# Graph attention and a routed expert layer: expert counts by bf16 products at the end, result rows grouped by partition, tiles transposed back after fewer merges, and the usual path first behind the guard's branch

## The diff under test

The count per expert is no longer kept up batch by batch. A batch takes its first slots from three bf16 rows whose sum is the constant first slot, and adds the one-hot rows of every earlier tile by matmuls; what does not depend on the batch's own tile is put ahead of the wait for it. After attention 22 matmuls count all choices for the guard. The router's bias is split into three bf16 parts, made by GpSimd. Batches, scatters and load groups are cut anew, the loads of expert rows go to two queues, two more normalisations go from GpSimd to VectorE, and the filler matmuls ahead of the last tile's transposes go. The place of a token in the result buffer is p * 11 + t in place of t * 128 + p, so that the tiles of one partition lie side by side, and the final loads and adds are in four groups. A tile of merged columns is transposed back as soon as its own columns are merged. In every engine but GpSimd the usual path stands in the If and the general one in the Else; VectorE's two bodies change places likewise.

```diff
-        first_slot = sb("first_slot", [1, E])
-        next_slot = sb("next_slot", [1, 2, E])
+        first_slot = sb("first_slot", [1, 3, E], BF16)
+        bias_parts = sb("bias_parts", [1, 3, E], BF16)
+        bias_rest = sb("bias_rest", [1, E])
...
-        SUMS = [(0, 5), (5, NT - 1), (NT - 1, NT)]
+        SUMS = [(0, 4), (4, 8), (8, NT - 1), (NT - 1, NT)]
...
-        BATCHES = ((0, 2), (2, 4)) + tuple((v, v + 1) for v in range(4, NT))
+        CONSTANTS = 14
+
+        BATCHES = ((0, 2), (2, 4), (4, 6)) + tuple((v, v + 1) for v in range(6, NT))
         PLACE_AT = {v1 + 2: b for b, (v0, v1) in enumerate(BATCHES)}
 
-        SCATTER_FIRST = {10: (6,)}
-        SCATTER_AT = {5: (0, 1), 7: (2, 3), 8: (4,), 9: (5,), 10: (7,), 11: (8,), 12: (9,), 13: (10,)}
-        ON_DVE = 8
-
-        GROUPS = ((0, 3), (3, 9), (9, 18), (18, MT))
+        SCATTER_AT = {5: (0, 1), 7: (2, 3), 9: (4, 5), 10: (6, 7), 11: (8,), 12: (9,), 13: (10,)}
+        ON_DVE = 6
+
+        GROUPS = ((0, 2), (2, 6), (6, 15), (15, MT))
         META_AT = {1: 0, 5: 1, 11: 2, 19: 3}
...
+        def merges_for(m):
+
+            j = last_pair_of(m)
+            return 2 * j + (1 if P * (m + 1) - PAIR * j <= TOP else 2)
+
         def back_at(e):
 
-            return sum(2 * last_pair_of(m) + 4 <= e for m in range(MT))
+            return sum(merges_for(m) + 2 <= e for m in range(MT))
...
-        batch_counts = rank_bank[0:1, 2 * E:3 * E]
+        all_counts = o_bank[0][0:1, 2 * D:2 * D + E]
...
-            for g, (m0, m1) in enumerate(GROUPS):
+            for g in (0, 2):
+                m0, m1 = GROUPS[g]
...
-            with sp.If(general > 0):
+            with sp.If(general < 1):
+                for j in range(WPAIRS, JP):
+                    sp.wait_ge(y_ps, 2 * (j - WPAIRS) + 2)
+                    load_weights(j % WPAIRS, 2 * j)
+                for i in range(OUTS):
+                    sp.wait_ge(y_out[i], 16 * MT // OUTS)
+                for g, (t0, t1) in enumerate(SUMS):
+                    n = rows_of(t0)
+                    sp.dma_start(y2[0:n, 0, t0:t1, :], y_dram[0:NP, :].rearrange("(p t) d -> p t d", p=P)[0:n, t0:t1, :]
+                                 ).then_inc(y2_in[g], 16)
...
-            for slots in (first_slot[:, :], next_slot[:, 0, :]):
-                by_pair = slots.rearrange("o (j k) -> o j k", k=2)
-                pool.iota(by_pair[:, :, 0], [[PAIR, JP]], base=0, channel_multiplier=0,
+            for k, (even, odd, base) in enumerate(((P, -P, -P), (PAIR - P, P - PAIR, P - PAIR), (0, 0, 1))):
+                by_pair = first_slot[:, k, :].rearrange("o (j k) -> o j k", k=2)
+                pool.iota(by_pair[:, :, 0], [[even, JP]], base=0, channel_multiplier=0,
                           allow_small_or_imprecise_dtypes=True).then_inc(const_made, 1)
-                pool.iota(by_pair[:, :, 1], [[-PAIR, JP]], base=1 - PAIR, channel_multiplier=0,
+                pool.iota(by_pair[:, :, 1], [[odd, JP]], base=base, channel_multiplier=0,
                           allow_small_or_imprecise_dtypes=True).then_inc(const_made, 1)
+            pool.wait_ge(small_in, 16 * LOADS)
+            link(pool.tensor_copy(bias_parts[:, 0, :], br_row[:, :]))
+            link(pool.tensor_tensor(bias_rest[:, :], br_row[:, :], bias_parts[:, 0, :], ALU.subtract))
+            link(pool.tensor_copy(bias_parts[:, 1, :], bias_rest[:, :]))
+            pool.tensor_tensor(bias_parts[:, 2, :], bias_rest[:, :], bias_parts[:, 1, :], ALU.subtract).then_inc(const_made, 1)
...
-            pool.iota(rows2[:, :, TOK], [[P, NT]], base=NP, channel_multiplier=1,
+            pool.iota(rows2[:, :, TOK], [[1, NT]], base=NP, channel_multiplier=NT,
...
-                for v in SCATTER_FIRST.get(t, ()):
-                    scatter(v)
...
+            act.wait_ge(scattered, 16 * 2 * NT)
+            for g in (1, 3):
+                m0, m1 = GROUPS[g]
+                act.dma_start(xg[:, m0:m1, :], padded[m0 * P:m1 * P, :].rearrange("(m p) c -> p m c", p=P)
+                              ).then_inc(xg_in[g], 16)
...
+            def first_slots(g):
+                for k in range(3):
+                    pe.matmul(signed_slots[:, g, :], ones_bf[0:1, :], first_slot[:, k, :], start=(k == 0), stop=False)
+
+            def ranks_ahead(b):
 
                 v0, v1 = BATCHES[b]
                 if b == 0:
                     pe.wait_ge(const_made, CONSTANTS)
-                needs(pe, rank_read, 2 * b)
+                needs(pe, rank_read, b)
+                first_slots(0)
+                for u in range(v0):
+                    for k in range(2):
+                        pe.matmul(signed_slots[:, 0, :], ones_bf[:, :], oh[:, u, k, :], start=False, stop=False)
+
+            def ranks(b):
+
+                v0, v1 = BATCHES[b]
+                pe.wait_ge(oh_ready, b + 1)
                 for v in range(v0, v1):
-                    pe.matmul(signed_slots[:, v - v0, :], ones_f[0:1, :], next_slot[:, b % 2, :], start=True, stop=False)
-                    if v == v0:
-                        pe.wait_ge(oh_ready, b + 1)
-                    for u in range(v0, v):
-                        pe.matmul(signed_slots[:, v - v0, :], ones_bf[:, :], oh[:, u, 0, :], start=False, stop=False)
-                        pe.matmul(signed_slots[:, v - v0, :], ones_bf[:, :], oh[:, u, 1, :], start=False, stop=False)
+                    if v > v0:
+                        first_slots(v - v0)
+                        for u in range(v):
+                            for k in range(2):
+                                pe.matmul(signed_slots[:, v - v0, :], ones_bf[:, :], oh[:, u, k, :], start=False, stop=False)
                     pe.matmul(signed_slots[:, v - v0, :], before[:, :], oh[:, v, 0, :], start=False, stop=False)
-                    pe.matmul(signed_slots[:, v - v0, :], before[:, :], oh[:, v, 1, :], start=False, stop=True)
-                for v in range(v0, v1):
-                    pe.matmul(batch_counts, ones_bf[:, 0:1], oh[:, v, 0, :], start=(v == v0), stop=False)
-                    last = pe.matmul(batch_counts, ones_bf[:, 0:1], oh[:, v, 1, :], start=False, stop=(v == v1 - 1))
+                    last = pe.matmul(signed_slots[:, v - v0, :], before[:, :], oh[:, v, 1, :], start=False, stop=True)
                 last.then_inc(rank_ps, 1)
+
+            def count_all():
+                for v in range(NT):
+                    for k in range(2):
+                        last = pe.matmul(all_counts, ones_bf[:, 0:1], oh[:, v, k, :], start=(v == 0 and k == 0),
+                                         stop=(v == NT - 1 and k == 1))
+                last.then_inc(counts_ps, 1)
...
-                        if t == NT - 1:
-                            keep_clock(pt_bank[0], 10)
...
+                def logits_ahead():
+
+                    m = rows_of(t - 2)
                     if t == 2:
                         pe.wait_ge(bT_ready, 2)
+                        pe.wait_ge(const_made, CONSTANTS)
                     needs(pe, top_ready, t - 2)
-                    pe.matmul(c_bank[0:m, 0:E], ones_f[0:1, 0:m], br_row[:, :], start=True, stop=False)
+                    for k in range(3):
+                        pe.matmul(c_bank[0:m, 0:E], ones_bf[0:1, 0:m], bias_parts[:, k, :], start=(k == 0), stop=False)
...
+                    transpose_p(0)
+                    transpose_p(1)
+                    if has(t - 2):
+                        row_transposed()
+                    transpose_p(2)
+                    weigh(0)
+                    if t in PLACE_AT:
+                        ranks_ahead(PLACE_AT[t])
+                    weigh(1)
+                    if t in PLACE_AT:
+                        ranks(PLACE_AT[t])
+                    if has(t - 2):
+                        logits_ahead()
+                        logits_of_tile()
                     weigh(2)
+                elif t >= NT:
+                    ranks_ahead(PLACE_AT[t])
+                    if has(t - 2):
+                        row_transposed()
+                    ranks(PLACE_AT[t])
+                    if has(t - 2):
+                        logits_ahead()
+                        logits_of_tile()
 
             attention_steps(step)
+            count_all()
...
-                pe.wait_ge(yT_ready, 2 * last_pair_of(m) + 2)
+                pe.wait_ge(yT_ready, merges_for(m))
...
-            with pe.If(general > 0):
+            with pe.If(general < 1):
+                keep_clock(y_bank[1], 14)
...
-                dve.tensor_tensor(next_slot[:, (b + 1) % 2, :], next_slot[:, b % 2, :], batch_counts, ALU.add).then_inc(rank_read, 1)
...
-                if has(t - 1) and ON_DVE <= t - 1 < NT - 1:
+                if ON_DVE <= t - 1 < NT - 2:
...
+                if t == NT - 1:
+                    normalised(NT - 2, q)
...
-            link(dve.tensor_tensor(counts[:, :], next_slot[:, len(BATCHES) % 2, :], first_slot[:, :], ALU.subtract))
+            dve.wait_ge(counts_ps, 1)
```

(97 more changed lines are left out.)

## The program it belongs to

```
def reference(x, adj, a, Wr, br, W1, b1, W2, b2):
    # adj: 1354 x 1354, 0 or 1; x: 1354 x 128
    h = layernorm(x)
    e = leaky_relu(h @ a[:128] + (h @ a[128:]).T, 0.2)
    x = x + softmax(where(adj > 0, e, -9e15), axis=1) @ h
    xf = layernorm(x)                          # 64 experts, 128 -> 256 -> 128
    topk_logits, topk_idx = top_k(xf @ Wr + br, 2)
    gates = softmax(topk_logits)
    combine = zeros((T, 64)).at[arange(T)[:, None], topk_idx].add(gates)
    for e in range(64):
        out = out + combine[:, e:e+1] * (relu(xf @ W1[e] + b1[e]) @ W2[e] + b2[e])
    return x + out
```

## Where the time went without the edit

| | |
|---|---|
| time, median of 3 runs | 186.45 us (186.24 to 187.65) |
| the profiled execution's own time / span | 186.39 us / 184.6 us |
| PE busy | 147.3 us (80%) |
| DVE busy | 133.5 us (72%) |
| POOL busy | 92.7 us (50%) |
| ACT busy | 74.4 us (40%) |

### Its profile

How to read it: one execution, slowest core, us unless ns; L and a number is a source line. 1 busy time by engine, 2 the same in 40 slices (tenths; PEclk the granted TensorE clock), 3 DMA queues, 4 the chain that set the end, 5 groups by cost and what they waited for, 6 DMA issues and landing times.

```text
span 184.6 us, 3590 instructions
## 1 busy us (share of the span) xinstructions
PE 147.3 (80%) x1141; PEld 126.5 (69%) x1143; DVE 133.5 (72%) x475; ACT 74.4 (40%) x152; POOL 92.7 (50%) x104
## 2 busy tenths in 40 slices
PE   7598598999997999996129999999999999991000
PEld 2153488978886988784015998989999999991000
DVE  4777999799998898657500988898778888880061
ACT  0138998886785764400001233233333233222000
POOL 2560009586789888747720054464546556456000
PEclk9969999999999999996558999999999999998555
DMA  4999997956556996101117999998996001101483
GB/s 123 299 395 417 356 325 238 297 161 211 178 146 186 312 337 205 43 17 44 44 27 198 300 326 302 268 294 271 300 292 216 31 28 44 46 28 43 140 218 107
DMA packets 40355, 36.06 MB, mean 195 GB/s; under 512 B 2824, under 2 KB 37680, under 8 KB 40334
## 3 DMA queue, kind: packets, MB, share of 16 engines
q1 hardware_dynamic: 36368, 31.10, 55.8%
q0 software_dynamic: 1984, 3.81, 6.1%
q10 hardware_dynamic: 1982, 0.89, 1.9%
HBM read 28.84 MB, written 6.94 MB: 194 GB/s over the span
## 4 chain that ended last, share of the span: by engine, by line
PE 48%; DVE 17%; POOL 14%; issue 8%; DMA 8%; ACT 1%; DVEq 0%; ACTq 0%; SPq 0%; POOLq 0%
PE bank L725 14%; PE bank L735 13%; POOL padded_rows L456 6%; PE bank L677 5%; PE bank L605 4%; POOL rows L470 4%; POOL rstd L466 4%; DMA pT<-expert_rows 3%; DMA x_sb<-in_x_dram 3%; DVE low L905 3%; DVE soft L881 2%; PE bank L743 2%; PE bank L714 2%; DVE hidden L977 2%; PE bank L614 1%
## 5 line engine op out<-in xcount | busy, mean ns | idle before, releaser
L488 POOL DMA_INDIRECT expert_rows<-relu_s,dst_i x36 | 34.5, 958 | 42.1 <-ACT relu_s L568 39.9
L977 DVE TENSOR_SCALAR hidden<-bank,b1T 128x96 f32<-128x96 f32 x128 | 34.6, 312 | 17.3 <-PE bank L725 16.1
L735 PE MATMUL bank<-hidden,w_ring 128*128 128x96 f32 x256 | 38.9, 275 | 0.0
L725 PE MATMUL bank<-pT,w_ring 128*128 128x96 f32 x256 | 37.8, 271 | 0.8 <-DVE hidden L977 0.5
L725 PEld LDWEIGHTS bank<-pT,w_ring 128*128 128x128 f32 x256 | 33.6, 192 | 1.8 <-issue 1.7
L735 PEld LDWEIGHTS bank<-hidden,w_ring 128*128 128x128 f32 x256 | 33.6, 192 | 0.0
L677 PE MATMUL bank<-hx,pT 128*128 128x129 f32 (+1 forms) x242 | 31.5, 279 | 1.1 <-ACT pT L538 1.1
L677 PEld LDWEIGHTS bank<-hx,pT 128*128 128x128 f32 (+1 forms) x242 | 28.4, 187 | 2.5 <-ACT pT L538 2.0
L456 POOL DMA_INDIRECT padded_rows<-rows x22 | 24.5, 1115 | 8.8 <-issue 5.3
L568 ACT ACTIVATE relu_s<-bank,gate 128x128 f32<-128x128 f32 x36 | 12.8, 366 | 26.7 <-PE bank L743 26.7
L560 ACT COPY pT<-bank 128x128 f32<-128x128 f32 x36 | 9.1, 265 | 32.3 <-PE bank L714 32.3
(11 more groups left out here) (111 smaller groups left out, 177.2 us busy)
## 6 DMA issues: line engine op xcount, KB each, us to landing
w_ring<-in_L_ffn_W_dram SPq DMA_DIRECT2D x64, 256.0 KB, 4.7
adj_sb<-in_adj_dram SPq DMA_DIRECT2D x10, 677.0 KB, 6.1
padded_rows<-w_ring SPq DMA_DIRECT2D x1, 2394.0 KB, 16.0
adj_sb<-padded_rows SPq DMA_DIRECT2D x1, 1197.0 KB, 10.3
pT<-expert_rows SPq DMA_DIRECT2D x2, 320.0 KB, 5.1
pT<-expert_rows ACTq DMA_DIRECT2D x2, 320.0 KB, 5.6
out_dram<-x SPq DMA_DIRECT2D x2, 320.0 KB
adj_sb<-padded_rows SPq DMA_DIRECT2D x1, 598.5 KB, 5.5
```

Source lines behind the costliest of these rows:

```text
L488: pool.indirect_dma_start(y_dram, bass.IndirectOffsetOnAxis(ap=dst_i[:, m:m + 1], axis=0), y_rows[:, m % OUTS, :], None).then_inc(y_out[m ...
L725: last = pe.matmul(h_bank[k][:, c * CAP:(c + 1) * CAP], w1_ring[:, s, c * P:(c + 1) * P], xT[:, at:at + CAP], start=True, stop=True)
L735: last = pe.matmul(y_bank[k][:, 0:CAP], w2_ring[:, s, c, :], hidden[:, e % 4, c, 0:CAP], start=(c == 0), stop=(c == HC - 1))
L977: dve.tensor_scalar(hidden[:, e % 4, c, 0:CAP], h_bank[e % 2][:, c * CAP:(c + 1) * CAP], b1T[:, c, e:e + 1], 0.0, ALU.add, ALU.max).then_i ...
```

## On the chip

New time over old: 1.013, so slower.

| | before | after |
|---|---|---|
| time, median | 187.05 us (6 runs, 186.24 to 188.15) | 190.18 us (6 runs, 188.95 to 190.48) |
| ratio to before, 95% interval | | 1.013 (1.008 to 1.018) |
| profiled execution's time / span | 186.39 / 184.6 us | 188.95 / 187.2 us |

The change made the kernel about 1.3% slower by the ratio, 3.13 us by the medians. First the forty slices of the page after, to be laid beside those of before.

The account below looks back on a forecast made before the run. TensorE was taken as bound by unchanged matmuls through the experts, so gains come from the gap before them, the tail and attention: 186.45 - 2.3 - 2.4 - 0.5 = 181.25 us. Predicted 181.2 us, range 178.2 to 184.6.

Parts of the forecast that it names:

- Attention: In attention, two normalisations leave GpSimd and cheaper bias products offset repeated one-hot products: 0.5 us gained.
- The scatter chain: Between attention and experts, the chain of row scatters should move earlier by about 2 us; net gain of this gap 2.3 us.
- the reciprocal deviation of tile 9: In the scatters after attention, rstd of tile 9 no longer waits behind two scatters; part of the about 2 us.
- The branch: After the guard's flag, the fall-through side shortens TensorE's 4.82 us without work by 2 to 3 us.
- the expert rows bind: Ahead of the experts, the rows' load sets the start: last scatter ends at 93.84, load issued at 96.52.
- the 22 count matmuls: Before the guard, these cost 1 to 2 us, which the shorter branch pays for.
- The experts: Slices 22 to 35: TensorE busy nine tenths or more, matmuls left alone, so no time gained there.
- The tail: After the experts, last scatter about 0.9 us sooner, end of adds another 1.5 us forward; net gain 2.4 us.
- The way to a slower end: Attention to end: lower clock sooner, one-hot strings, guard and scatters 3 us later, tail regains 1: about 188.5 us; slower 0.05.

## Looking back

### Why the prediction was wrong

The prediction was 181.2 us, 5 us faster; the kernel became 3 us slower. The main cause is a collision in one attention step that the change brought about: GpSimd's normalisation of tile 5 met VectorE's softmax and mask passes, took 3.59 us instead of 0.80, and held TensorE for 4.45 us, after which TensorE ran about 5.5 us at 1.2 GHz. That step is 4.84 us longer than before. It is shown: with one wait on VectorE that keeps the pass off that operation, and nothing else, the changed kernel took 183.93 instead of 190.18 us, and was 2.0% (1.0 to 2.9%) faster than before. The second cause is an idle TensorE ahead of the experts, followed by half clock; with eight more filler matmuls there the changed kernel took 186.98 us.

- **Attention, forecast 0.5 us shorter.** This step hid the costliest error. It counted work (two normalisations off GpSimd, cheaper products) and did not ask which operations run at the same time. By tile 6 attention was indeed 1.65 us ahead (0.46 of it from ahead of the first tile), and it won 1.27 us again later; the one step between lost 4.84. What opened the collision was the merging of tiles 4 and 5 into one batch: VectorE no longer had a one-hot operation between its index search and its softmax pass, and the pass began 0.04 us after GpSimd's operation. With the two tiles as batches of their own, and their scatters one step apart, the operation took 0.79 us and the kernel was faster than before by 2.6% (1.9 to 3.3%). The hint was in the trace of before: the rows operation took 0.80 us where no pass started with it and 3.27 to 3.66 us where one did, only that TensorE did not wait for those.
- **The scatter chain, forecast 2 us earlier.** It came 2.74 us later: 1.92 us inherited from attention, 0.82 us of its own. The forecast was that the reciprocal deviation of tile 9 would no longer wait behind scatters. VectorE's wait for it did go (2.48 us before, none after), but for the last tile VectorE idled 1.84 us, 0.39 us before, since the scatters of tiles 4 to 7 were moved together. With tile 4 scattered a step earlier again this wait was 0.66 us, and the last scatter came 9.66 us after the last tile's attention result, against 10.84 us.
- **The branch, forecast 2 to 3 us shorter.** From the flag to the filler on TensorE it took 1.07 us instead of 4.42 (the forecast's 4.82 us run to the first matmul on record, and one filler matmul is not on record), 3.35 us less. The forecast rightly held that the expert rows bind, and set this saving only against the 22 count matmuls (forecast 1 to 2 us, 1.33 us in the trace). It missed what the saving does at the filler: a filler that starts sooner also ends sooner than the rows come.
- **The experts, taken as fixed.** They took 2.93 us longer, with the same matmuls. The filler, started earlier relative to the rows, ended 1.11 us before they came; TensorE idled, and ran at 1.2 GHz from about 104 to 110.7 us. With 22 instead of 14 filler matmuls the experts ran at 2.4 GHz from the start and took 65.90 us, as before the change (65.91), though attention still stalled. With this and the wait together the kernel took 182.28 us, a little less of a gain than the two alone summed. The time at half clock is not the same in every trace: it was about half as long with the wait, but also with the stall left in and only the result rows and groups put back. So what sets its length stays open.
- **The tail, forecast 2.4 us shorter.** Right, with 2.71 us in the trace of the changed kernel, and 1.5 to 2.5 us in three others with the same tail. The last scatter went 0.89 us sooner after the last expert matmul (forecast 0.9); that this is due to the tiles transposed back sooner is likely, but was not tested alone. The rest came from reading results in longer rows and smaller groups: with those two undone the time from last scatter to end was 15.16 us, against 13.29 to 14.47 with them and 15.11 before the change.
- **The way to a slower end.** The rival was: without filler the clock falls sooner, strings of one-hot products hold up the steps, guard and scatters come 3 us later, and the end is near 188.5 us. The guard did come 2.80 us later and the last scatter 2.74, but by another road: with the wait on VectorE alone they came 1.47 and 1.87 us earlier than before, with the same strings and no more filler. Nor did the clock fall sooner without the filler ahead of the last tile (0.92 from 80 to 92 us, 0.69 before).

With the wait and the longer filler together the kernel is 5.2 us faster than before (182.28 against 187.47 us), the size of the forecast gain. That is in part luck: in that trace attention is 2.96 us shorter from the first tile to the last (forecast 0.5), the scatter chain behind it 0.86 us longer (forecast 2 us shorter), and the tail 1.52 us shorter (forecast 2.4).

The Trainium skill bears on the collision: "SBUF — State Buffer", section "Who interferes with whom", says that VectorE and GpSimd share a pair of ports to SBUF (the core's on-chip memory), that a VectorE instruction with two SBUF inputs contends with a GpSimd instruction that reads SBUF, and that issue order decides who blocks. Both passes read two SBUF tensors, and the trace agrees that the loser is held up until they are over (3.59 us for 0.80 us of work). On order it agrees only in part: with a lead of 0.51 us GpSimd kept its 0.79 us and VectorE's one-hot operation stretched from 0.29 to 0.42 us, but with a recorded lead of 0.04 us GpSimd lost, as it did with one of 0.10 us earlier in the same trace (3.67 us, from 40.41 us).

On the clock, the Trainium skill, "TensorE: Matmul & The Clock Gate", section "HAM oscillation — how this bites in real kernels", tells of a kernel in which waits for a DMA between groups of matmuls bring the clock back to half. The trace agrees in kind, with shorter waits than that kernel's: idle times of 1.11 and 0.53 us, then 0.50 granted from 104 to 110 us.

### What to carry to other kernels

Before moving an operation in a pipeline, look for the short GpSimd operations that another engine waits for, and ask which long VectorE pass will now start with them: here a lead of 0.51 instead of 0.04 us decided between 0.8 and 3.6 us, and a cheap wait on VectorE was the cure. A saving ahead of a wait that something else ends becomes idle time, and here TensorE's idle time cost again afterwards at half clock; size the filler to reach the arrival of the data. A stage whose work is unchanged is not a stage whose time is unchanged, if the change alters how TensorE enters it. A total that comes out right does not show that its terms were.

### What the runs showed of the hardware that was not expected

- A GpSimd operation that starts 0.04 us ahead of a VectorE pass stayed blocked over two passes in a row (57.17 to 60.21 us) and did not get in between them.
- With the usual path on the fall-through side, the time from flag to filler on TensorE was 1.07 us, against 4.42 us with it behind the general path: 3.35 us less. The two sides were not swapped alone.
- TensorE's clock, back at 2.4 GHz at about 100.5 us after 5.6 us of filler at 1.2 GHz, fell again at about 103.9 us, after idle times of only 1.11 and 0.53 us. It fell at the start of the experts also with the wait on VectorE and with the result rows put back, where TensorE idled 1.23 and 1.33 us after the same 14 filler matmuls; in the two traces with 22 it did not.
